# Routing inside the self-attention loop in five groups of tiles, and expert results scattered as each block ends

### What is the reference?

```python
xn = _rmsnorm(x, w_ln1)
q, k, v = xn @ Wq.T, xn @ Wk.T, xn @ Wv.T     # 16 heads of 16, causal softmax in sequences of 64
x = residual + h @ Wo.T                       # called x1 in the kernel
xn = _rmsnorm(x, w_ln2)
logits = xn @ Wr.T                            # 8 experts
top_logits, top_idx = jax.lax.top_k(logits, 2)
probs = jax.nn.softmax(top_logits, axis=-1)
y = Wd @ (silu(Wg @ xn) * (Wu @ xn))          # for the two experts of each row
out = x + sum of the two y, each times its prob
```

### Which lines change?

- The router and the places of the rows are computed for five groups of tiles (0 to 2, 3 and 4, 5, 6, 7). Each tile's transposes, router matmuls and logits stand inside the self-attention loop, two iterations behind; the group steps stand at fixed places in and behind the loop.
- The router weights are multiplied by w_ln2 once, and the row's RMS factor is left out of routing, since it is positive and the order of the logits doesn't change; the difference of the two top logits is multiplied by it later.
- The rows are scattered as they are, with two more numbers each: where their result belongs, and the first choice's expert. The RMS factor of each row is computed anew for each block (a square with a sum on ScalarE, two operations on GpSimd), and goes in as the scale of the silu and in the product.
- The result of a block is scattered by GpSimd with one indirect DMA to a DRAM tensor `results`, in which the two results of a row lie side by side. At the end eight plain transfers bring them in.
- In the first stage of the kernel a subtraction on the context (`ctxT_l`) goes from GpSimd to VectorE, and a wait for the context's transfer stands later.

```diff
+RW = DM + 2
+OWN = 514
 BLOCKS = NB * SQ * 2 // P + NE - 1
 EXTRA = BLOCKS - NE
 SLOTS = (NE + 2) * NB * SQ
-GROUP = NT // 2
+GROUPS = ((0, 3), (3, 5), (5, 6), (6, 7), (7, 8))
...
+        x1_rows = reg_a[:, 0:NT * RW].rearrange("p (t d) -> p t d", t=NT)
+        x1 = x1_rows[:, :, 0:DM]
+        attn_raw = reg_a[:, NT * RW:NT * RW + 2048]
...
+        results = nc.dram_tensor("results", (OWN + 2 * NB * SQ, DM), F32).ap()
...
-            for g in range(2):
-                sp.wait_ge(scattered[g], 16 * 2 * GROUP)
+            sp.wait_ge(scattered[0], 16 * 2 * 5)
+            sp.wait_ge(scattered[1], 16 * 2 * 3)
...
-                k = i - 4
-                sp.wait_ge(S["y_out"], k + 1)
-                store_y(k)
-            for k in range(BLOCKS - 4, BLOCKS):
-                sp.wait_ge(S["y_out"], k + 1)
-                store_y(k)
+            for k in range(4):
+                sp.wait_ge(sent[k], 16 * turns[k])
+            for t in range(NT):
+                sp.dma_start(y_two[t], results[OWN + 2 * P * t:OWN + 2 * P * (t + 1), :].rearrange("(p j) d -> p (j d)", j=2)
+                             ).then_inc(ld_xg[t // 2], 16)
...
             def self_proj(t):
                 pe.wait_ge(S["hT"], t + 1)
+                if 1 <= t < NT - 1:
+                    pe.wait_ge(S["xl"], t)
                 for k in range(KC):
-                    ins = pe.matmul(R[3][:, DM:2 * DM], hT[:, t % 2, P * k:P * (k + 1)], wo_self[:, k, :],
+                    ins = pe.matmul(wo2_at[t], hT[:, t % 2, P * k:P * (k + 1)], wo_self[:, k, :],
                                     start=k == 0, stop=k == KC - 1)
                 ins.then_inc(S["wo2_mm"], 1)
...
-            def route(g):
-
-                pe.wait_ge(S["xl"], 2 * g + 2)
-                if g == 0:
-                    pe.wait_ge(ld["wr"], 16)
-                for j in range(GROUP):
-                    t = GROUP * g + j
-                    for k in range(KC):
-                        ins = pe.matmul(Y[2 * g][:, NE * j:NE * (j + 1)], xl[:, k, P * t:P * (t + 1)], wr_raw[:, k, :],
-                                        start=k == 0, stop=k == KC - 1)
-                ins.then_inc(S["route_mm"], 1)
+            def x1_transposes(t):
+                pe.wait_ge(S["x2"], t + 1)
+                if t >= 1:
+                    pe.wait_ge(S["xl"], t)
+                for k in range(KC):
+                    ins = pe.transpose(x1T_at[t][:, P * k:P * (k + 1)], x1[:, t, P * k:P * (k + 1)], ident[:, :])
+                ins.then_inc(S["xT_mm"], 1)
+
+            def route(t):
+
+                pe.wait_ge(S["xl"], t + 1)
+                for k in range(KC):
+                    ins = pe.matmul(logit_at[t], xl[:, k, P * t:P * (t + 1)], wr_raw[:, k, :],
+                                    start=k == 0, stop=k == KC - 1)
+                ins.then_inc(S["logits_mm"], 1)
...
+                if g >= 1:
+                    pe.wait_ge(S["mine"], 2 * g)
+                for h in range(g):
...
+            for t in range(NT):
+                pe.wait_ge(S["s2_exp"], t + 1)
+                if t >= 1:
+
+                    pe.wait_ge(S["pt2"], t)
+                for g in range(8):
+                    ins = pe.transpose(R[g // 4][:, P * (g % 4):P * (g % 4 + 1)],
+                                       probs2[:, t % 2, P * g:P * (g + 1)], ident[:, :])
+                ins.then_inc(S["pt2_mm"], 1)
+                if t == 7:
+                    ranks(1)
+                if t >= 2:
+                    x1_transposes(t - 2)
+                if t >= 1:
                     self_out(t - 1)
+                if t == 5:
+                    ranks(0)
                 if t + 2 < NT:
                     self_scores(t + 2)
-                if t < NT:
-                    pe.wait_ge(S["pt2"], t + 1)
-                    for b in range(2):
-                        for g in range(8):
-                            ins = pe.matmul(R[2][64 * b:64 * (b + 1), VW * g:VW * (g + 1)],
-                                            pt2[t % 2][:, P * g + 64 * b:P * g + 64 * (b + 1)],
-                                            vexp[:, 2 * t + b, g, :], start=True, stop=True)
-                    ins.then_inc(S["av2_mm"], 1)
-                if t == NT - 2:
-
-                    pe.wait_ge(S["s2_sub"], NT - 1)
-                    x_transposes(4, (0,), Y)
+                if t >= 2:
+                    route(t - 2)
+                pe.wait_ge(S["pt2"], t + 1)
+                for b in range(2):
+                    for g in range(8):
+                        ins = pe.matmul(R[2][64 * b:64 * (b + 1), VW * g:VW * (g + 1)],
+                                        pt2[t % 2][:, P * g + 64 * b:P * g + 64 * (b + 1)],
+                                        vexp[:, 2 * t + b, g, :], start=True, stop=True)
+                ins.then_inc(S["av2_mm"], 1)
                 if t >= 1:
                     self_proj(t - 1)
-                if t == NT - 1:
-                    route(0)
-                    self_out(NT - 1)
-                    ranks(0)
-
-
-            x_transposes(4, (1,), Y)
-            route(1)
-            ranks(1)
-            pe.wait_ge(S["mine"], 4)
-            for g in range(2):
-                ins = pe.matmul(Y[2][:, 128:128 + NE], ones_b, mine_sum[:, g, :], start=g == 0, stop=g == 1)
+
+            self_out(NT - 1)
+            x1_transposes(NT - 2)
+            self_proj(NT - 1)
+            route(NT - 2)
+            ranks(2)
+            x1_transposes(NT - 1)
+            route(NT - 1)
+            ranks(3)
+            ranks(4)
+            pe.wait_ge(S["mine"], 2 * len(GROUPS))
+            for g in range(len(GROUPS)):
+                ins = pe.matmul(count_at, ones_b, mine_sum[:, g, :], start=g == 0,
+                                stop=g == len(GROUPS) - 1)
             ins.then_inc(S["route_mm"], 1)
...
-            def x_out(hf):
-                act.wait_ge(S["xT_mm"], 4 * 4 + 2 * hf + 1)
-                copy(xT_half(xl, 0, hf), Y[2 * hf][:, :], w_ln[:, 1, 0:1]).then_inc(S["xl"], 1)
-
-            def rms_normed(hf):
-
-                act.wait_ge(S["rstd"], 2 * 4 + hf + 1)
-                for t in range(4 * hf, 4 * hf + 4):
-                    copy(nb[:, t, :], x1[:, t, :], rstd[:, t:t + 1]).then_inc(S["normed"], 1)
-
+            def x_out(t):
+                act.wait_ge(S["xT_mm"], 4 * 4 + t + 1)
+                copy(xl[:, :, P * t:P * (t + 1)], x1T_at[t].rearrange("p (k n) -> p k n", k=KC)).then_inc(S["xl"], 1)
+
+            act.wait_ge(ld["wr"], 16)
+            for k in range(KC):
+                copy(wr_raw[:, k, :], wr_raw[:, k, :], w_ln[:, 1, k:k + 1])
...
+                if t >= 2:
+                    x_out(t - 2)
...
+                act.wait_ge(S["xg_rstd"], i + 1)
+                act.activation(silu_buf[:, i % 2, :], Y[i % 2][:, :], ACT.Silu,
+                               scale=row_rstd[:, i % 4:i % 4 + 1]).then_inc(S["silu"], 1)
+
+            def row_square(i):
+                act.wait_ge(ld_xg[i % 4], 16 * (i // 4 + 1))
+                act.activation(pt2[1][:, DM * (i % 4):DM * (i % 4 + 1)], xg[i % 4][:, 0:DM], ACT.Square,
+                               accum_out=row_sq[:, i % 4:i % 4 + 1]).then_inc(S["xg_sq"], 1)
...
+            def take_logits(t):
+                dve.wait_ge(S["logits_mm"], t + 1)
+                link(dve.tensor_copy(logits[:, t, :], logit_at[t]))
...
             def top_two(g):
 
-                dve.wait_ge(S["route_mm"], 2 * g + 1)
-                s = slice(GROUP * g, GROUP * (g + 1))
-                link(dve.tensor_copy(logits[:, s, :].rearrange("p t e -> p (t e)"), Y[2 * g][:, 0:NE * GROUP]))
+                s = slice(*GROUPS[g])
+                if g >= 3:
+                    take_logits(s.start)
                 for t in range(s.start, s.stop):
                     ins = dve.max(top8[:, t, :], logits[:, t, :])
                 link(ins)
...
                     ins = dve.max_index(top8_at[:, t, :], top8[:, t, :], logits[:, t, :])
                 link(ins)
                 link(dve.tensor_copy(top_at[:, s, :], top8_at[:, s, 0:2]))
-                n = 2 * GROUP
-                dve.tensor_tensor(mine[:, g, :, :], iota8[:, :].unsqueeze(1).broadcast_to([P, n, NE]),
+                dve.tensor_copy(x1_rows[:, s, DM + 1:RW], top_at[:, s, 0:1])
...
+            def take_ranks(g):
+                dve.wait_ge(S["route_mm"], g + 1)
+                s = slice(2 * GROUPS[g][0], 2 * GROUPS[g][1])
+                n = s.stop - s.start
+                link(dve.tensor_tensor(pick[:, 0:n, :], rank_at[g].rearrange("p (s e) -> p s e", s=n), mine[:, s, :], ALU.mult))
+
             def slots(g):
 
-                dve.wait_ge(S["route_mm"], 2 * g + 2)
-                n = 2 * GROUP
-                p = pick[:, 0:n, :]
-                link(dve.tensor_tensor(p, Y[2 * g + 1][:, 0:NE * n].rearrange("p (s e) -> p s e", s=n), mine[:, g, :, :],
-                                       ALU.mult))
```

(191 more changed lines are left out.)

79 lines of the change are left out of this document (27 added, 52 removed).

### What did one profiled run look like?

One profiled execution on the slowest core, in us unless ns is written; L12 is line 12 of the kernel. 1 busy time (PEld: TensorE's weight loads), 2 busy tenths in 40 slices (PEclk: granted clock), 3 DMA queues, 4 the chain that ended last, 5 costly groups with the idle time before them and its releaser, 6 DMA issues.

```text
span 705.4 us, 12321 instructions
## 1 busy us (share of the span) xinstructions
PE 602.9 (85%) x4823; PEld 485.6 (69%) x4823; DVE 366.6 (52%) x751; ACT 314.0 (45%) x640; POOL 242.8 (34%) x263
## 2 busy tenths in 40 slices
PE   1798999999999887999999879799734999999920
PEld 0687999999998875878888767366632666666610
DVE  5467677777767784545555566555431333222213
ACT  2588788787775363544444312434320222222100
POOL 4355555455443231242222255762072000000044
PEclk9999999999999999999999979899856999999975
DMA  9995000002000030000000000200232699999524
GB/s 330 380 367 201 3 1 2 1 1 99 39 1 2 0 130 21 2 1 1 0 0 1 1 1 0 90 1 1 113 149 68 223 308 318 320 318 317 192 62 132
DMA packets 31874, 74.05 MB, mean 105 GB/s; under 512 B 3536, under 2 KB 23248, under 8 KB 28112
## 3 DMA queue, kind: packets, MB, share of 16 engines
q1 hardware_dynamic: 28960, 68.10, 27.4%
q0 software_dynamic: 1536, 4.20, 1.9%
q10 hardware_dynamic: 1328, 1.05, 0.5%
HBM read 56.69 MB, written 16.65 MB: 104 GB/s over the span
## 4 chain that ended last, share of the span: by engine, by line
PE 69%; DVE 13%; POOL 8%; ACT 4%; issue 2%; DMA 2%; POOLq 0%; DVEq 0%; SPq 0%; ACTq 0%
PE bank L846 11%; PE bank L420 10%; PE bank L421 8%; PE bank L422 8%; PE bank L866 6%; PE bank L452 5%; POOL rnorm L1628 3%; PE bank L488 3%; PE bank L716 2%; PE bank L651 2%; DVE norm_buf L1280 2%; DVE sumsq L1276 2%; PE bank L809 2%; PE bank L430 1%; PE bank L856 1%
## 5 line engine op out<-in xcount | busy, mean ns | idle before, releaser
L1604 POOL TENSOR_TENSOR probs<-probs,srec 128x512 f32<-128x512 f32 x32 | 33.5, 1046 | 102.2 <-DVE srec L1369 72.3
L1280 DVE TENSOR_TENSOR norm_buf<-norm_buf,rnorm 128x512 f32<-128x512 f32 x64 | 42.7, 688 | 48.8 <-POOL rnorm L1628 48.8
L1158 ACT ACTIVATE ctxT<-bank 128x512 f32<-128x512 f32 x23 | 13.8, 598 | 115.7 <-PE bank L846 115.7
L1249 DVE TENSOR_TENSOR act_r<-bank,act_r 128x512 fp32r<-128x512 f32 x64 | 41.0, 683 | 42.8 <-ACT act_r L895 42.6
L420 PE MATMUL bank<-w_r,act_r 128*128 128x256 f32 x192 | 58.4, 304 | 3.8 <-POOL w_r L1610 3.4
L1628 POOL TENSOR_TENSOR rnorm<-sumsq_eps,neg_half 128x4 f32<-128x4 f32 (+1 forms) x48 | 58.8, 1225 | 3.8
L1748 POOL DMA_INDIRECT reg_a<-rows,slot x8 | 7.6, 953 | 146.4 <-DMA rows<-kT 144.2
L421 PE MATMUL bank<-w_r,act_r 128*128 128x256 f32 x192 | 54.0, 282 | 0.0
L422 PE MATMUL bank<-w_r,act_r 128*128 128x256 f32 x192 | 53.9, 281 | 0.0
L895 ACT ACTIVATE norm_buf<-bank 128x512 f32<-128x512 f32 x64 | 38.4, 600 | 28.3 <-PE bank L422 28.3
L895 ACT ACTIVATE qT<-bank 128x512 f32<-128x512 f32 x36 | 21.4, 599 | 64.8 <-PE bank L422 64.6
(11 more groups left out here) (247 smaller groups left out, 1682.6 us busy)
## 6 DMA issues: line engine op xcount, KB each, us to landing
reg_c<-in_gu SPq DMA_DIRECT2D x12, 1024.0 KB, 5.6
rows<-reg_e SPq DMA_DIRECT2D x1, 10240.0 KB, 33.2
reg_c<-in_dn SPq DMA_DIRECT2D x12, 512.0 KB, 6.3
reg_d<-in_gu SPq DMA_DIRECT2D x6, 1024.0 KB, 5.7
reg_e<-in_gu SPq DMA_DIRECT2D x5, 1024.0 KB, 5.8
reg_c<-in_wo SPq DMA_DIRECT2D x2, 2048.0 KB, 12.1
reg_d<-in_dn SPq DMA_DIRECT2D x6, 512.0 KB, 6.6
reg_d<-rows SPq DMA_DIRECT2D x23, 128.0 KB, 3.3
```

The lines of the kernel that those rows point to most:

```text
L1249: dve.tensor_tensor(ac_l[:, :, t:t + 4, half].rearrange("p h t q -> p t h q"), bank[:, :].rearrange("p (t h q) -> p t h q", t=4, h=2), f(a ...
L1280: dve.tensor_tensor(raw[:, j, :, :], raw[:, j, :, :], rnorm[:, j, :].unsqueeze(2).broadcast_to([P, 4, HD]), ALU.mult).then_inc(L0["scaled" ...
```

### How fast was the old version?

| what | before |
|---|---|
| time, median of 3 runs | 711.42 us (709.81 to 714.65) |
| the profiled execution's own time | 707.17 us |
| span of its trace | 705.4 us |
| TensorE busy | 602.9 us (85%) |
| VectorE busy | 366.6 us (52%) |
| ScalarE busy | 314.0 us (45%) |
| GpSimd busy | 242.8 us (34%) |
| share of TensorE in the chain that ended last | 69% |
| share of GpSimd in that chain | 8% |
| mean granted clock of TensorE | 0.942 |

### Faster or slower?

Run time went down by 4.1%.

| what | before | after |
|---|---|---|
| time, median of 4 runs each, same chip | 712.64 us (709.81 to 714.65) | 683.17 us (681.74 to 685.11) |
| ratio after to before, 95% interval | | 0.9591 (0.9547 to 0.9635) |
| the profiled execution's own time | 707.17 us | 681.74 us |
| span of its trace | 705.4 us | 679.9 us |
| mean granted clock of TensorE | 0.942 | 0.969 |

The kernel is 4.1% faster, 29.5 us by the medians. The two traces differ by 25.5 us: the profiled execution of before took 707.17 us, less than any of its timed ones. What follows counts in the traces.

What follows compares the result with a forecast made beforehand. TensorE idles at both ends of the expert stage, behind GpSimd's serial scatters and the final gathers; the blocks stay TensorE-bound. Terms -16 - 14 + 1.5 - 1, about -30 us, gave 682 us, range 673 to 692.

Steps and rivals of the forecast that it cites:

- a sum of four terms: Whole kernel: -16 (start of expert blocks), -14 (end), +1.5 (loop), -1 (first stage), about -30 us.
- about 16 us earlier: Between last x1 and first expert matmul: last scatters end near 517 instead of 534 us, so blocks start about 16 us earlier.
- the last scatters then end near 517 us: Behind the loop: with six scatters left after it, the last end near 517 us instead of 534.
- The steps counted for tile 7: From tile 7's x1: about 1 us transposes and copy, 0.5 router, 2.5 two top-two steps, 1.4 ranks and slots.
- 14 us: Kernel's end: one scatter and eight plain transfers replace a store and 16 gathers; sums end near 688 instead of 702.
- the sums can end near 688: Kernel's end: scatter 1.3 us, some 2.4 to land; transfers about 6.5 together, some 2 to the first; 688 instead of 702.
- +1.5 us net: Loop: added transposes, router matmuls (about 0.8 us in six iterations) and ScalarE waits, less normalising and block transposes; +1.5 us.
- -1 us: Start of the kernel: a GpSimd subtraction leaves the path, 1 us saved.
- Rival, the row scale comes too late and each block costs 1.4 us more: Expert blocks: GpSimd gives row scale late, 23 blocks cost 1.4 us more each, 713 us; chance of over 1% slower 0.02.

### Why was the prediction right, and where its sizes were off?

The forecast was 682 us by a sum of four terms; 683.2 us were measured. The main cause is that GpSimd issues indirect DMAs one by one, 1.27 us apart, and that at both ends of the expert stage 16 of them stood on the chain that sets the end; now four scatters are left behind the last place, and one behind the last block. With all 16 scatters of rows held until the last place is known, the kernel took 699.06 us, with ten held 691.32 us, with the results gathered at the end by 16 indirect DMAs 698.35 to 699.24 us, and with all 16 scatters held and the results gathered 712.12 us, against 683.2 us of the changed kernel and 710.57 us of the kernel before on the same chip (711.34 on the chip of the 698.35).

- **Start of the blocks, "about 16 us earlier" counted from x1 of tile 7.** Right in mechanism, too large by 2.7 us: from the addition of the last tile into x1 to the first expert matmul it was 28.0 us (511.09 to 539.09) and is 14.75 (510.13 to 524.88), 13.2 less. The step that was mis-sized is "the last scatters then end near 517 us". The steps counted for tile 7 (1 + 0.5 + 2.5 + 1.4 us behind 511.09) put its last place at 516.5 us and leave 0.5 us for the scatters, less than one of them takes. In the trace the last place is known 4.5 us after x1 (514.59 us), and the places of tile 6 only 0.5 us before those of tile 7 (written from 513.94 and 514.42 us on). So four scatters are left, the last one starts at 518.18 us and ends at 519.14, 4.6 us behind the last place. It also lands later: 3.5 us from its start to the load of the rows (518.18 to 521.64) against 2.5 before (533.23 to 535.71), and 2.6 to 3.1 in the six other traces of the changed kernel and its variants. The expert weights were still coming in then (273 GB/s from 511 to 526 us); that they were the reason is argued, not shown.
- **End, "14 us".** From the start of the last result's copy, 12.4 us less to the last sum (27.5 to 15.1) and 11.6 less to the end of the span, as the output's last store ends 3.3 us behind the sums and not 2.5. The one scatter was counted as 1.3 us and 2.4 to land; the trace has 2.4 us from its start to its landing. The step that was mis-sized is "the sums can end near 688": 2 us and 6.5 us were counted for the transfers and nothing for sums behind them. In the trace the transfers of tiles 4 and 5 land 8.1 us after the first was issued (664.68 to 672.79), and then eight sums in 3.75 us, those of tiles 4 to 7, still have to be done.
- **Loop, "+1.5 us net".** From the first division by the softmax sum to the last x1 the loop took 49.1 us and takes 50.8, +1.7. Up to the divided attention output of tile 7 it lost 4.7 us (43.4 to 48.1), behind it it won 3.0. Timeline of before and of after, the divided attention output of tiles 3 to 5 leaving PSUM (start, duration):

```profile
480.11 0.42 DVE L1477 TENSOR_TENSOR norm_buf<-bank,row_rec 128x256 f32<-128x256 f32 x1
...
486.45 0.42 DVE L1477 TENSOR_TENSOR norm_buf<-bank,row_rec 128x256 f32<-128x256 f32 x1
...
492.78 0.42 DVE L1477 TENSOR_TENSOR norm_buf<-bank,row_rec 128x256 f32<-128x256 f32 x1
```

```profile
479.31 0.42 DVE L1512 TENSOR_TENSOR norm_buf<-bank,row_rec 128x256 f32<-128x256 f32 x1
...
486.55 0.42 DVE L1512 TENSOR_TENSOR norm_buf<-bank,row_rec 128x256 f32<-128x256 f32 x1
...
494.71 0.42 DVE L1512 TENSOR_TENSOR norm_buf<-bank,row_rec 128x256 f32<-128x256 f32 x1
```

  A tile's iteration went from 6.33 to 7.24 us (0.8 forecast, 0.9 measured), and the one in which the first group's top two and ranks stand to 8.16 us. Against it, the way from this operation on tile 7 to the last x1 fell from 5.65 us (505.44 to 511.09) to 2.65 (507.48 to 510.13), as the router matmuls of tiles 0 to 3 no longer stand there.
- **First stage, "-1 us".** As forecast: the first projection matmul starts 1.23 us earlier, and at 420 us of the trace 0.9 us of it are left (the same matmul at 419.98 before and 419.08 after). Timeline of before and of after, first stage:

```profile
20.14 0.55 PE L420 MATMUL bank<-w_r,xT_h 128*128 128x256 f32 x1
```

```profile
18.91 0.56 PE L427 MATMUL bank<-w_r,xT_h 128*128 128x256 f32 x1
```

- **Between these two**, the trace of after is another 1.7 us ahead where no code was changed: from that matmul near 420 us to the first division of the loop it took 42.0 us before (419.98 to 462.01) and 40.3 after (419.08 to 459.38). It is the clock: from 440 to 460 us it was granted 0.83 before and 0.91 after. With only the last ten scatters held, a change that acts later, the trace has 0.83 there and 42.0 us (417.51 to 459.53); with all 16 held it has 0.91 and 40.1 us (418.51 to 458.61). A second trace of the changed kernel has 0.83 and 41.7 us (419.37 to 461.06). Of the 25.5 us between the traces about 1.7 are therefore not the change's.
- **Rival, the row scale comes too late and each block costs 1.4 us more.** It did not happen: 136.6 against 136.3 us for the 23 blocks. (Its 23 x 1.4 us are 32 us, which puts it at 714 us rather than the 713 of the prediction.) Once the first rows are there, the longest wait of TensorE in the blocks is 0.7 us, and none is for a row scale.

In sum -16 - 14 + 1.5 - 1 = -29.5 stood against -13.2 - 11.6 + 1.7 - 0.9 - 1.7 + 0.3 = -25.4 in the traces and -29.5 in the medians (-27.9 when both kernels were timed again on another chip, 711.34 to 683.43). The two steps taken too large come to 5 us. The median is nevertheless within 1.2 us of the forecast because the sum was taken off the median of before, and the medians lie 4 us further apart than the two profiled executions. So the mechanism was right, and that the number came out this close is in part luck. The mean clock alone does not explain the 4 us: the profiled execution of before has a span of 705.4 us at 0.942, and 24 other executions of that kernel, on two other occasions, have 706.3 to 714.5 us at 0.947 to 0.936. What does stays open.

### What carries over to other kernels?

Count the indirect DMAs that stand between the last index and the first use: each costs its issue time on GpSimd (1.27 us here), whatever else is idle. Letting six start early gained 7.7 us, six times that. Letting the other ten go as their places came gained 8.2 us and not 12.7, as four of them still had to wait for the last places. An index computation that is spread into the loop before is worth its cost (0.9 us of the loop a tile here) only for the DMAs it lets go early. By the same count the last group should be small, as should the one before it when both become ready together; other groups were not tried. Where the same scattering can be done block by block beside a busy TensorE, the tail keeps one DMA and plain transfers instead of 16 gathers.

### What did the runs show of the hardware?

**GpSimd and VectorE stop one another.** Before, four VectorE multiplications took 3.32 us beside a GpSimd subtraction of two SBUF operands. Timeline of before, first stage:

```profile
9.41 2.34 POOL L1597 TENSOR_TENSOR w_r<-ctxT,w_r 128x1024 fp32r<-128x1024 f32 x1
9.54 3.32 DVE L1188 TENSOR_SCALAR norm_buf<-x_res,mean_var,rstd 128x256 f32<-128x256 f32 x4 [1.58 <-POOL rstd L1589]
```

And of after:

```profile
8.02 1.19 DVE L1255 TENSOR_TENSOR w_r<-ctxT,w_r 128x1024 fp32r<-128x1024 f32 x1
8.19 1.11 POOL L1632 TENSOR_SCALAR var_eps<-mean_var 128x4 f32<-128x4 f32 x1 [6.84 <-DVE mean_var L1206]
...
10.55 1.38 DVE L1211 TENSOR_SCALAR norm_buf<-x_res,mean_var,rstd 128x256 f32<-128x256 f32 x4 [1.34 <-POOL rstd L1633]
```

The first of the four took 2.36 us and ended at 11.90 us, 0.15 us after the subtraction; the other three took 0.4 us each. With the subtraction on VectorE the same four take 1.38 us, and now GpSimd's 4-element operation, 0.24 us before, takes 1.11, ending 0.1 us after VectorE's subtraction. The Trainium skill, "SBUF — State Buffer", section "SBUF: two separate sides", says that the one that starts first holds the port pair which the two engines share for its whole instruction and that the other engine fully waits, for VectorE operations of certain kinds. By that rule the loser pays the rest of the winner's instruction, and these rows agree in both directions.

**A scatter of 128 rows of 1 KB lands 2.40 us after the start of its issue** when little else moves (662.13 to 664.53 us). The Trainium skill, "DMA: Bandwidth & Descriptors", section "Anatomy of one DMA — SWDGE (gpsimd) path", puts a transfer on this path at about 2.0 us and its bytes at 436 GB/s; worked out from this page, an estimate of 2.3 us. The trace agrees.

**One program has two clocks at the end of the loop.** From 503 to 513 us the granted clock was 1.00, all of it at 2.4 GHz, in three of the seven traces of the changed kernel and its variants and 0.66 to 0.68, a good part of it at 1.2 GHz, in four; the three had 0.91 in the stretch from 440 to 460 us, the four 0.83. Ahead of the fall TensorE was busy 41.2 of the 43 us from 460 to 503 at a clock of 1.00 in the changed kernel's second trace, and 40.6 of 43 in its first, which had no fall. The fall costs: from the first division of the loop to the last scatter the same program took 63.3 us with it (461.06 to 524.36) and 58.8 without (459.38 to 518.18), 4.5 us. What decides between them no run here shows.
